# Parameters in three transfers on ScalarE's queue, expert weights behind the early rows, mask rows behind x, more fillers, new ranks

## The diff under test

Parameters come in three tensors, packed on the host, on ScalarE's queue. SyncE's queue begins with the four chunks of x; the expert weights wait for the last chunk of x and stand in SyncE's order behind the placing of the early rows; the load of the mask rows waits for the last chunk of x, and their placing is a scheduled unit. The threshold for fillers is higher, and higher still while projections are left (FILL_AREA). EXP_PAIRS goes from 2 to 1, UP_BANKS from 3 to 4, and the whole TABLE of ranks is another. The heads of the weights wait for each expert tensor by itself. Code for OVERLAP and COPIED, both unused, changes too.

```diff
-MAX_PAIRS, EXP_PAIRS, UP_BANKS = 1, 2, 3
-FIRST_EXPS_WAIT_FOR = NB
-ARRIVALS = {("x_in", 0): 3.1, ("x_in", 1): 6.0, ("x_in", 2): 7.6, ("x_in", 3): 9.0, ("mix_w",): 6.0, ("mix_v",): 7.0,
-            ("bo_in",): 8.0, ("head_w",): 12.0, ("vectors_in",): 6.0, ("w_in",): 20.0, ("fbo_in",): 15.0}
-BUSY_FROM = {"pe": 5.8, "act": 4.3, "dve": 3.1, "pool": 4.5, "sp": 16.0}
+MAX_PAIRS, EXP_PAIRS, UP_BANKS = 1, 1, 4
+ARRIVALS = {("x_in", 0): 3.2, ("x_in", 1): 5.5, ("x_in", 2): 7.0, ("x_in", 3): 8.5, ("mix_w",): 6.5, ("mix_v",): 8.0,
+            ("bo_in",): 8.0, ("head_w",): 12.0, ("vectors_in",): 6.5, ("w_in",): 20.0, ("fbo_in",): 12.0}
+BUSY_FROM = {"pe": 5.8, "act": 4.3, "dve": 3.1, "pool": 4.5, "sp": 3.0}
...
-TOPLESS_SINGLES = (6, 5, 4)
+TOPLESS_SINGLES = (6,)
 CROWDED = 0
-SAME_SHAPE = 1.5
+SAME_SHAPE = 0.7
+EXPERTS_AFTER_ROWS = True
...
-TABLE = {"ab": (-3, 3, 1.5, -2), "attT": (-1.5, -1.5), "att_turn": (-0.7, -0.3), "clear": (-3, -2, -3),
...
+TABLE = {"ab": (-0.7, 1.5, 0.7, 6), "attT": (6, 3), "att_turn": (3, -2), "clear": (-0.7, -2, -2, 1.5),
...
-WARM_AREA, WARM_WINDOW, WARM_COLUMNS = 4100, 3.4, 256
+WARM_AREA, FILL_AREA, WARM_WINDOW, WARM_COLUMNS = 4500, 5200, 3.4, 256
...
+    add(("hidden",), "pool", 0.75, 2.0, [("x_in", NC - 1)], -4)
...
+    add(("masks",), "sp", 4.2, 3.0, [("hidden",)], -4)
+    for n in range(3):
+        add(("experts", n), "sp", 0.5, 6.0 + 2.5 * n, [("place", 0, 2, 1)] if EXPERTS_AFTER_ROWS else [("masks",)], (-3, n))
...
-            add(("whead", n, q), "act", 0.1 + 1.8 / HEAD_PIECES, 0.1, [("w_in",)], (WHEAD_RANK, n * HEAD_PIECES + q))
+            add(("whead", n, q), "act", 0.1 + 1.8 / HEAD_PIECES, 0.1, [("experts", n)], (WHEAD_RANK, n * HEAD_PIECES + q))
...
-                if e == "pe" and sum(a for at, a in heat if at > now - WARM_WINDOW) < WARM_AREA:
+                if e == "pe" and sum(a for at, a in heat if at > now - WARM_WINDOW) < (FILL_AREA if qk_left else WARM_AREA):
...
-                load_x(0)
-                sp.dma_start(mats_s[:, 0:3, :], mats[:, 0:3, :]).then_inc(sem("mix_weights_loaded"), 16)
-                load_x(1)
-                sp.dma_start(mats_s[:, 3:4, :], mats[:, 3:4, :]).then_inc(sem("mix_out_loaded"), 16)
-                load_x(2)
-                load_x(3)
-                sp.dma_start(mats_s[:, 4:8, :], mats[:, 4:8, :]).then_inc(sem("head_weights_loaded"), 16)
-                sp.dma_start(fbo_r[:, :], rows[1].partition_broadcast(P)).then_inc(sem("fbo_loaded"), 16)
-                for n, w in enumerate((w1, w2)):
-                    sp.dma_start(w_s[n][:, :, :], w).then_inc(sem("expert_weights_loaded"), 16)
-                sp.dma_start(gate_s[:, :], gate_w).then_inc(sem("gate_loaded"), 16)
-                sp.dma_start(w3_s[:, :, :, :], w3).then_inc(sem("down_loaded"), 16)
...
+                for c in range(NC):
+                    load_x(c)
+
+                def load_experts(n):
+
+                    sp.wait_ge(x_in[NC - 1], 16)
+                    if n < 2:
+                        sp.dma_start(w_s[n][:, :, :], (w1, w2)[n]).then_inc(sem(f"w{n + 1}_loaded"), 16)
+                    else:
+                        sp.dma_start(w3_s[:, :, :, :], w3).then_inc(sem("down_loaded"), 16)
+                def place_masks():
+                    sp.wait_ge(sem("hidden_rows_loaded"), 16)
...
-                g_.dma_start(hidden_bf[:, :], hidden_rows).then_inc(sem("hidden_rows_loaded"), 16)
...
+                def load_hidden():
+                    pool.wait_ge(x_in[NC - 1], 16)
+                    g_.dma_start(hidden_bf[:, :], hidden_rows).then_inc(sem("hidden_rows_loaded"), 16)
...
-                act.dma_start(cols[:, :], vectors).then_inc(sem("vectors_loaded"), 16)
-                act.dma_start(bo_r[:, :], rows[0].partition_broadcast(P)).then_inc(sem("bo_loaded"), 16)
+                act.dma_start(mix_s[:, :], mix_params).then_inc(sem("mix_params_loaded"), 16)
+                act.dma_start(out_s[:, :], out_params).then_inc(sem("out_params_loaded"), 16)
+                act.dma_start(head_s[:, :], head_params).then_inc(sem("head_params_loaded"), 16)
```

More of the change, by code:

```diff
@@ L78 @@
              for pair in ((BOTH,) if W * (t + 1) - at < BANK else range(HH_GROUP))]
[L79 to L82, removed]
 POOL_BANKS = 7
 PAIRS, SINGLES, LATE_SINGLES = (0, 2, 4), (6,), (6, 5, 4, 3, 2, 1, 0)
-MAX_PAIRS, EXP_PAIRS, UP_BANKS = 1, 2, 3
-FIRST_EXPS_WAIT_FOR = NB
-ARRIVALS = {("x_in", 0): 3.1, ("x_in", 1): 6.0, ("x_in", 2): 7.6, ("x_in", 3): 9.0, ("mix_w",): 6.0, ("mix_v",): 7.0,
-            ("bo_in",): 8.0, ("head_w",): 12.0, ("vectors_in",): 6.0, ("w_in",): 20.0, ("fbo_in",): 15.0}
-BUSY_FROM = {"pe": 5.8, "act": 4.3, "dve": 3.1, "pool": 4.5, "sp": 16.0}
+MAX_PAIRS, EXP_PAIRS, UP_BANKS = 1, 1, 4
+ARRIVALS = {("x_in", 0): 3.2, ("x_in", 1): 5.5, ("x_in", 2): 7.0, ("x_in", 3): 8.5, ("mix_w",): 6.5, ("mix_v",): 8.0,
+            ("bo_in",): 8.0, ("head_w",): 12.0, ("vectors_in",): 6.5, ("w_in",): 20.0, ("fbo_in",): 12.0}
+BUSY_FROM = {"pe": 5.8, "act": 4.3, "dve": 3.1, "pool": 4.5, "sp": 3.0}
 PLACED_BY = {(0, 0): "act", (0, 1): "sp", (1, 0): "act", (1, 1): "sp"}
 OVERLAP = False
+TANH_UNITS = EXPERTS * KH if OVERLAP else 0
 SILU_RANK, HID_RANK = (4,), 1
@@ new lines @@
+TABLE = {"ab": (-0.7, 1.5, 0.7, 6), "attT": (6, 3), "att_turn": (3, -2), "clear": (-0.7, -2, -2, 1.5),
+         "coeff": (-0.7, 0.7, -3, -0.3), "combine": (3, 0.3), "ctx": (-2, 0, 0, 0, -2, 0, -2, 6), "down": (2, 1.5),
+         "exp": (-0.3, 0.3, 0, 0, -0.3, -1.5, 0, 0.7), "experts": (0.7, -0.7, 1.5),
+         "exponential": (0.3, 0.3, -0.3, 2), "gap": (1.5, -3), "gate": (-0.3, 0.7), "gating0": (-0.3, -1.5),
+         "gating1": (-0.3, -2), "gating2": (1.5, -2), "hid": (-0.3, -0.3), "hidden": (-3,), "hzT": (3,),
+         "hz_turn": (0, -0.3), "join": (0.3, -1.5, -3, 2, -1.5, -6, -0.3, -3),
+         "keep": (0.7, 0.7, 0.7, -1.5, 6, 2, -1.5), "logits": (0.3, -3), "make_x1": (6, 3, -0.3, -0.3),
+         "masks": (0.7,), "max": (0, 6, -1.5, 0.7, 0, -0.3, -0.7, -0.7), "mix": (3, -2, 6, -0.7),
+         "mix_out": (3, 0.7, -3, 0.3), "mom_x": (0, -2, 6, 6), "mom_x1": (-6, 0, -1.5, -6), "move": (3,),
+         "norm": (2, 3), "norm_x": (6, -1.5, -6, -1.5), "norm_x1": (6, -0.7, -0.7, -2), "ones": (0.3,),
+         "part1": (-1.5, 0.7, 6), "part2": (-1.5, -6, -3, -6), "part3": (6, -1.5), "place": (0.3,),
+         "power": (0.3, -1.5, -1.5, -2, 2, -0.3, -0.3), "pv": (2, 1.5, 6, -2, -1.5, 0, -1.5, 0.3),
+         "qk": (0, -6, -3, -6), "recip": (0.3, 0.3, 0.7, 0, 0.7, -6, -1.5, 0.3), "resid": (0, 6),
+         "residual": (-3, -0.3, -1.5, 6), "rests": (0, -0.7, -6), "root": (-0.3, -6),
+         "rows": (-6, 0, 6, -1.5, -1.5, 0.7, -0.3, -1.5), "rr": (-3, 3, -1.5), "rs0": (-6, 0, 0.7, 2),
+         "rstd1": (-1.5,), "scale": (-2, 0, 0, -0.3, -6, 0.3, -0.7, 1.5), "scale_shift": (-3, -0.3, 2, 1.5),
+         "silu": (-2, 2), "split": (3, -0.7), "square_sum": (0, 3, -0.3, 6), "squares": (1.5, 0, 2),
+         "top": (-1.5, -1.5, 1.5, 3, -3, -0.3, -6, -0.3), "triangles": (1.5,), "turn": (0, -2, 0, 1.5),
+         "turn2": (-3, -2, 0, -2), "turn_ctx": (-1.5, -0.3, -2, 0, 0.7, 1.5, -0.7, 1.5),
+         "turn_max": (-2, 0, 3, 3, -2, 3, -0.7), "turned": (3, 1.5, 3), "up": (3, 0.7), "v2": (2, -6, 0.3, -0.7),
+         "vb": (-6, 2, 6, -3), "vop": (-2, 2, 0.3), "vproj": (0.3, 0.7, -0.3, 0.3), "whead": (0.7, 0.7),
+         "wo": (-0.7, -0.7), "wrest": (-2, 0, 0, -0.3, 2, -0.7, 6, 0.7, 0, -3, 0.7, -0.7, -0.3, 0.7, -0.3, 0.7),
+         "xbo": (6, 0, 1.5, -0.3)}
@@ L127 @@
 GAP_STEPS = 8
-WARM_AREA, WARM_WINDOW, WARM_COLUMNS = 4100, 3.4, 256
+WARM_AREA, FILL_AREA, WARM_WINDOW, WARM_COLUMNS = 4500, 5200, 3.4, 256
 def part_of(u):
-    if u[0] in ("max", "top", "copy"):
+    if u[0] in ("max", "top"):
         return next(c for c, (g, lo, hi) in enumerate(CONTEXTS) if g == u[1] and lo <= u[2] * P < hi)
@@ L215, in plan @@
         for q in range(HEAD_PIECES):
-            add(("whead", n, q), "act", 0.1 + 1.8 / HEAD_PIECES, 0.1, [("w_in",)], (WHEAD_RANK, n * HEAD_PIECES + q))
+            add(("whead", n, q), "act", 0.1 + 1.8 / HEAD_PIECES, 0.1, [("experts", n)], (WHEAD_RANK, n * HEAD_PIECES + q))
     for c, (g, lo, hi) in enumerate(CONTEXTS):
-        all_tops = [("top",) + u[1:] for u in MAX_UNITS if u[1] == g and lo <= u[2] * P < hi and u not in COPIED]
+        all_tops = [("top",) + u[1:] for u in MAX_UNITS if u[1] == g and lo <= u[2] * P < hi]
         add(("join", c), "dve", 0.15, 0.1, all_tops, 0)
@@ L240, in plan @@
         add(u, "pe", heads * w / 2400 + 0.02 + mask, 0.2, [("place", half, part, side) for half in range(1 + (u[2] >= TH)) for part in range(3)
[L241 to L249, removed]
+                                                                  for side in range(2)] + [("triangles",), ("masks",)], (2, n), 2)
+        add(("top",) + u[1:], "dve", 0.07 + SIDES * heads * w / 960, 0.1, [u], (2, n), 0, u)
     for h in range(2):
@@ L274, in plan @@
```

(83 more changed lines are left out.)

## The program it belongs to

```python
def attn(x, Wq, bq, Wk, bk, Wv, bv, Wo, bo):
    q = exp(-square(x @ Wq + bq) * 0.5)          # by head, width 8
    k = exp(-square(x @ Wk + bk) * 0.5)
    coeff = sum(q * k, axis=-1, keepdims=True)
    return (coeff * (x @ Wv + bv)) @ Wo + bo

def ffn(x):
    h = layernorm(x, ln1_scale, ln1_shift)
    x = x + softmax(causal((h @ wq) @ (h @ wk).T / sqrt(8))) @ (h @ wv) @ wo + bo
    h = layernorm(x, ln2_scale, ln2_shift)
    w = softmax over the top 2 of (h @ gate_w)    # 8 experts, 0 for the others
    y_e = (silu(h @ w1[e]) * (h @ w2[e])) @ w3[e]
    return x + sum_e(w[e] * y_e)

x = x + attn(layernorm(x), ...)
x = ffn(x)
```

## The kernel as it stood

| | |
|---|---|
| time, median of 3 | 149.51 us (148.8 to 149.82) |
| the profiled execution's own time | 149.86 us |
| its span, slowest core | 148.1 us |
| spans of the 8 cores | 141.9 to 148.1 us |
| TensorE busy | 128.5 us (87%) |
| VectorE busy | 106.3 us (72%) |
| ScalarE busy | 79.0 us (53%) |
| GpSimd busy | 41.5 us (28%) |
| DMA | 8.63 MB, 8209 packets |

### Its profile

How to read it: one execution, slowest core, us unless ns; L and a number is a source line. 1 busy time by engine, 2 the same in 40 slices (tenths; PEclk the granted TensorE clock), 3 DMA queues, 4 the chain that set the end, 5 groups by cost and what they waited for, 6 DMA issues and landing times.

```text
span 148.1 us, 3669 instructions; the slowest of 8 cores (141.9 to 148.1 us)
## 1 busy us (share of the span) xinstructions
PE 128.5 (87%) x1360; PEld 88.3 (60%) x1360; DVE 106.3 (72%) x285; ACT 79.0 (53%) x150; POOL 41.5 (28%) x74
## 2 busy tenths in 40 slices
PE   6951998957857989999899799999999999999992
PEld 2530776836433344445345244363699999999991
DVE  1319668862799988998989999727068888666562
ACT  5840357846552544675673875989943433422430
POOL 6708612499999980000000100001001010000000
PEclk9996599999999789999999999999999999999999
DMA  3789998057653300000000000000000000000001
GB/s 81 38 198 326 381 253 127 12 148 175 159 152 79 76 1 6 0 4 1 0 5 0 4 3 0 4 1 7 0 0 4 0 4 0 21 15 7 0 0 35
DMA packets 8209, 8.63 MB, mean 58 GB/s; under 512 B 1264, under 2 KB 7408, under 8 KB 7808
## 3 DMA queue, kind: packets, MB, share of 16 engines
q1 hardware_dynamic: 6144, 7.44, 19.2%
q10 hardware_dynamic: 2016, 0.86, 3.8%
q0 software_dynamic: 32, 0.10, 0.4%
HBM read 4.53 MB, written 0.26 MB: 32 GB/s over the span
## 4 chain that ended last, share of the span: by engine, by line
PE 61%; DVE 15%; DMA 8%; ACT 7%; issue 4%; ACTq 2%; SPq 1%; DVEq 0%
PE ps L1271 16%; DVE part_max L792 12%; PE ps L1217 11%; PE ps L1284 10%; PE ps L1196 7%; DMA xs<-x 6%; PE ps L1154 5%; ACT probs L1028 4%; DMA qop<-qp 2%; ACTq L552 2%; PE ps L1084 2%; PE ps L1180 1%; PE ps L1090 1%; PE ps L1096 1%; PE ps L1085 1%
## 5 line engine op out<-in xcount | busy, mean ns | idle before, releaser
L792 DVE TENSOR_REDUCE part_max<-ps 128x2 f32<-128x1024 f32 (+1 forms) x40 | 47.2, 1212 | 3.0 <-PE ps L1163 2.0
L1028 ACT ACTIVATE probs<-ps 128x1024 f32<-128x1024 f32 (+3 forms) x48 | 37.4, 818 | 19.8 <-PE ps L1204 16.4
L1217 PE MATMUL ps<-probs,vop 128*32 128x256 f32 (+3 forms) x384 | 24.4, 342 | 0.0
L1055 ACT ACTIVATE kp<-ps 128x256 f32<-128x256 f32 x32 | 12.3, 384 | 22.6 <-PE ps L1271 22.6
L927 DVE TENSOR_TENSOR kr<-ps,kp 128x256 f32<-128x256 f32 x32 | 13.4, 423 | 12.5 <-ACT kp L1055 12.4
L1154 PE MATMUL ps<-kop,qop 64*128 64x512 bf16 (+1 forms) x96 | 16.1, 356 | 4.2 <-DVE part_max L792 2.6
L1271 PE MATMUL ps<-h_head,w_head 128*128 128x256 f32 x64 | 19.6, 306 | 0.0
L1271 PE MATMUL ps<-h_head,w_rest 128*128 128x256 f32 x64 | 18.1, 282 | 0.0
L1271 PE MATMUL ps<-h_rest,w_head 128*128 128x256 f32 x64 | 18.0, 282 | 0.0
L1196 PE MATMUL ps<-qop,kop 64*128 64x256 bf16 (+3 forms) x192 | 15.8, 247 | 2.6 <-ACT probs L1028 1.3
L1284 PE MATMUL ps<-w_s,kr 128*128 128x128 f32 x128 | 17.0, 276 | 0.0
(11 more groups left out here) (128 smaller groups left out, 200.7 us busy)
## 6 DMA issues: line engine op xcount, KB each, us to landing
w_s<-w SPq DMA_DIRECT2D x3, 1024.0 KB, 11.0
kop<-kp SPq DMA_DIRECT2D x12, 128.0 KB, 2.8
qop<-qp ACTq DMA_DIRECT2D x12, 64.0 KB, 3.1
xs<-x SPq DMA_DIRECT2D x4, 128.0 KB, 8.9
kop<-hidden_bf SPq DMA_DIRECT2D x2, 256.0 KB, 12.2
mats_s<-mats SPq DMA_DIRECT2D x1, 256.0 KB, 8.5
qop<-hidden_bf SPq DMA_DIRECT2D x4, 64.0 KB, 12.5
yo<-y SPq DMA_DIRECT2D x2, 128.0 KB, 2.5
```

Source lines behind the costliest of these rows:

```text
L792: v.tensor_reduce(part_max[g][:, :, which, t, at // BANK], scores.rearrange("p s (i k) -> p s i k", i=heads), X, ALU.max)\
L1028: a.activation(probs[n % NB][:, :, 0:w].rearrange("p (s i) q -> p s i q", s=SIDES), bank_pair(("exp", n))[:, :, 0:HH_GROUP * w].rearrange( ...
L1055: a.activation(silu[u % UP_RING], bank(("up", u))[:, 0:HALF], ACT.Silu).then_inc(sem("silu_done"), 1)
L1217: last = t_.matmul(pvb[32 * i:32 * (i + 1), lo:hi], vop[:, j, g * HG + i, :], probs[n % NB][:, i % SIDES * HH_GROUP + i // SIDES, 0:hi - l ...
```

## Expected

The arrival of x was taken to bound the first 38 us. Sum: 149.5 - 3.0 (x) - 1.5 (clock) + 0.8 (late expert weights) = 145.8 us, range 141.0 to 150.5 us.

## Timing with the edit

The kernel now needs 1.3% more time.

The changed kernel takes 151.61 us (median, 151.23 to 151.72) against 149.66 us of the kernel before on the same chip: ratio 1.0131, 95% interval 1.0079 to 1.0183. It is slower by 1.3%. Its profiled execution has spans of 145.1 to 149.5 us on the eight cores, the kernel before 141.9 to 148.1 us.

A forecast was written before the change was run, and what follows sets the result against it.

The forecast's parts named there:

- the price of the late expert weights: Before the first maxima: expert weights start behind the early rows, as late rows are placed; weight heads beside first exponentials; +0.8 us.
- strongest counter-case: Expert weights delay late rows by most of 8.8 us, one exp score pair starves ScalarE: 152.5 us; slower by over 1%: 0.19.
- x earlier: In the head: parameters and experts out of the way, last x lands at about 8.7 us instead of 11.7; -3.0 us.
- The clock: From 12 to 20 us: earlier x and more fillers keep TensorE's clock up, returning some 1.5 us on the chain.
- Ranks and banks: New ranks reorder a stage with TensorE 23.09 and VectorE 22.60 busy of 25 us; little to win, counted zero.

## Review

### Why the prediction was wrong

**Main cause.** The change issues 3 MB of expert weights at 28.4 us, behind the operand rows of the early half of the tokens (the early rows) and in front of the late rows and of what the first exponentials wait for. The DMA engines are then nearly full until about 48 us (share 0.94 from 30 to 38 us, 0.96 from 38 to 50). Two transfers of 2 KB with the row maxima, issued at 39.2 and 39.9 us, let TensorE start the first scores for exponentials only at 49.29 us, and TensorE stands still for 8.25 us. With the expert weights issued right behind x instead, and every engine's order of other work the same, the pause was gone and the kernel took 147.03 us against 149.41 us for the kernel before; with one of the three megabytes issued later, 148.23 us. In the same session the kernel with the weights at 28 us and only the maxima rows on another queue took 151.74 us. The place of the expert weights thus costs 4.7 us net (151.74 - 147.03; 4.0 us by the two ratios to the kernel before, 1.0131 and 0.9863), and it turned a gain into a loss of 1.3%. It is a net figure, because weights right behind x cost the head, the work ahead of the first scores for the row maxima, 1.4 us. Within the changed kernel's own trace, the stretch from the first scores for the maxima to the first scores for the exponentials grew by 5.8 us in the mean of the cores (9.8 to 15.6), against 3.0 us gained ahead of it.

**The step that failed** is the price of the late expert weights. The prediction put 0.8 us on it; it was 4.0 to 4.7 us net, and 5.8 us in the stretch itself. It had the parts: 8.8 us of transfers at 359 GB/s, in a stretch where row transfers lie on the chain. But it gave no working for the 0.8 us, and named only the late rows and ScalarE's work on the heads of the weights. The two small transfers at the end of the maxima were not in the sum. They were easy to miss: at 2 KB they move almost no bytes, and before the change they cost 2.3 us from issue to use on the slowest core. The heads of the weights (the part that ScalarE splits off) did not stand beside the exponentials: ScalarE was through with them at 41.4 us, 8 us before the first scores for exponentials started. The crowded stretch was longer than 8.8 us as well: the last of the expert weights landed at about 44.3 us, 16 us after the first was issued, since on the slowest core everything together moved at 280 GB/s from 30 to 38 us and 214 from 38 to 50 rather than at 359. The prediction's strongest counter-case had the expert weights hold up the late rows and gave 152.5 us. That 151.61 us lies close to it is in part luck: it added an idle ScalarE from one pair of banks for the exponentials, and with the weights early the new banks and ranks cost nothing.

**x earlier: right, and a little more.** The last x was forecast at 8.7 us instead of 11.7. It was issued at 2.2 us and landed within 5.8 us, so by 8.0 us on the slowest core. VectorE's longest wait for x fell from 4.6 to 2.7 us on the profiled slowest cores.

**The clock: right in kind.** From 12 to 20 us the granted clock was 0.57 before, between its levels of 1.2 and 2.4 GHz, after TensorE had waited 4.1 us; after the change it was 1.00 with 7.20 us busy. Whether the earlier x or the added fillers did it was not tested apart. The terms for x and for the clock together were put at 4.5 us. The first max unit, which makes scores for the row maxima and ends the head, came 3.0 us earlier in the mean of the cores and 2.4 us on the latest one (37.55 to 35.12), so they were too large by 1.5 to 2 us. On two cores it still waited, 3.2 and 4.2 us, for a row transfer of the early half. The forecast read both terms off the slowest core, and the others had less to win: before, the first max unit starts 4.8 us apart on the earliest and the latest core, and the granted clock over 12 to 20 us was 1.00 on the two earliest cores and 0.57 on the three latest.

**Ranks and banks: no cost.** The prediction counted zero. With the weights early, the new ranks and banks took 147.03 us and the old ones 148.56 us, so they help by 1 to 1.5 us if anything: the intervals of the two ratios overlap slightly. With the old ranks and banks and the weights early, the parameters, queues and fillers gave 148.56 against 149.41 us, 0.9 us: the head gain survives only in part. Two things were seen with the weights right behind x and the new ranks. The placing of the mask rows began at 18.6 us instead of 11.7, and ScalarE was held by three issues of row transfers for 2.95 to 4.69 us instead of 2.01 to 2.39, so that TensorE waited for ScalarE for 2.2 to 4.3 us at once instead of 0.8 to 2.0. Behind such a wait the granted clock was 0.57 over 30 to 38 us on the slowest core. ScalarE's three issues fell while SyncE was still issuing the mask rows, which may be why they took long; that was not tested.

**What the pause did to the clock.** In the pause of the changed kernel the granted clock fell to 0.50, its level of 1.2 GHz, and stayed there until 54 us, though TensorE was busy again from 49.3 us; the four matmuls of the first exp unit (scores for the exponentials) took 0.61 us instead of 0.39 with the weights early. The Trainium skill, "TensorE: Matmul & The Clock Gate", section "What's actually happening", calls throttled the default state, which activity releases; this trace agrees. With the weights early the clock is 1.00 over 38 to 50 and 50 to 75 us on the slowest core (0.74 and 0.92 in the changed kernel, 0.99 and 0.94 before), and the part from the first exp unit to the end is 1 us shorter (99.1 against 100.1 us). That the clock makes this 1 us is not shown: with the old ranks and the weights early it is 99.95 us.

**The queue.** Moving the four small transfers of the first maxima rows from SyncE's to ScalarE's queue, with the weights still late, changed nothing: 151.74 us, first exp unit at 49.86 us. The Trainium skill, "DMA: Bandwidth & Descriptors", section "Issuing engines are not separate DMA queues", says that transfers of all issuing engines run on the same 16 DMA engines and interleave; that the time stayed agrees with it, but does not show it alone. Whether order within a ring or the share of the engines holds the small transfers up stays open, since ScalarE's queue had late rows in it too.

### What to carry to other kernels

A large transfer that nothing needs soon must be placed by what small transfer comes after it, not by what comes before it: look up every transfer issued within its time in flight, down to the 2 KB ones, and ask who waits for each. Price the early place too: there the same 3 MB cost the head 1.4 us. When a load is moved out of one crowded stretch, add its whole time to the stretch that it lands in, at the rate seen there with the other traffic. And a gain of the head counts only up to the first wait that it doesn't shift: here the head was 3.0 us earlier, and the wait for two transfers of row maxima, some 15 us after it, ended 2.9 us later than before.

### What the runs showed of the hardware

Without the backlog of expert weights a 2 KB transfer was in use at the latest 1.8 us after its issue with early weights (44.42 to 46.23 us, and 1.8 us on every core), and 2.3 us before (44.81 to 47.13 us). Behind the backlog it took 3.9 to 9.4 us on the eight cores (mean 7.1), with one of the three megabytes issued later 3.4 to 6.6 (mean 4.9), and from ScalarE's queue, which had late rows in it, 5.8 to 8.3 (mean 7.1). Small size bought nothing.

Issuing a transfer can hold the engine that issues it. With the expert weights right behind x, and the mask rows therefore still being issued by SyncE, three issues of rows of queries took ScalarE 2.95 to 4.69 us, and its own work stood behind them. In the changed kernel, where SyncE had issued the mask rows by 19.2 us, they took 2.01 to 2.39 us.

The placing of the mask rows fills the DMA engines at a low rate: from 12 to 20 us after the change, where it is what SyncE has in flight, a share of 0.80 moved 84 GB/s, while before a share of 1.00 moved 359 with the expert weights in flight. The busy share says how full the engines are; the rate doesn't.
